# Ten of seventeen unrolled pipeline items of a two-layer cross-attention kernel rolled into two hardware loops

**Profiler page.** The page is one execution under the profiler, slowest core; times in us unless marked ns, Lnnn a source line. Parts: engine busy times, 40 slices in busy tenths (PEclk is TensorE's granted clock), DMA queues, the critical chain, the costliest instruction groups (busy, mean ns, idle before and its releaser), DMA issues.

```text
span 1510.6 us, 31453 instructions
## 1 busy us (share of the span) xinstructions
PE 1448.7 (96%) x10944; PEld 1392.7 (92%) x10944; DVE 1017.6 (67%) x1504; ACT 1075.5 (71%) x2353; POOL 1092.7 (72%) x953
## 2 busy tenths in 40 slices
PE   5899999999999999999999999999999999999973
PEld 4899999999999999999999999999999999999962
DVE  3456676767767676776767667676776766777663
ACT  3577777777777777777777777777777777777771
POOL 4377776768778776778878777676777867777783
PEclk9899999999999999999999999999999999999996
DMA  6477767667676768777678677667767666776742
GB/s 163 90 139 125 130 110 129 108 113 149 105 129 127 101 122 129 132 134 146 116 131 150 134 136 128 97 119 123 135 94 121 130 97 126 121 129 91 107 69 36
DMA packets 127947, 180.19 MB, mean 119 GB/s; under 512 B 30128, under 2 KB 83504, under 8 KB 127792
## 3 DMA queue, kind: packets, MB, share of 16 engines
q1 hardware_dynamic: 127792, 178.18, 67.7%
HBM read 49.30 MB, written 11.01 MB: 40 GB/s over the span
## 4 chain that ended last, share of the span: by engine, by line
PE 88%; SPq 2%; DMA 2%; ACT 2%; DVE 2%; POOL 1%; issue 1%; DVEq 0%; POOLq 0%; ACTq 0%
PE proj L467 15%; PE proj L468 15%; PE proj L469 15%; PE sc L554 11%; PE pv L569 10%; PE pv L570 9%; PE sc L535 6%; PE sc L536 6%; DMA q_stack<-stage_hi 2%; PE sc L543 2%; SPq L388 1%; DVE row_max L754 1%; DMA pv_wide<-pv_sb 1%; SPq L386 1%; ACT e_ring L687 1%
## 5 line engine op out<-in xcount | busy, mean ns | idle before, releaser
L878 POOL TENSOR_TENSOR e_lo<-e_ring,e_hi 125x448 fp32r<-125x448 f32 x768 | 923.1, 1220 | 317.1 <-ACT e_ring L687 270.7
L754 DVE TENSOR_REDUCE row_max<-sc 112x1 f32<-112x752 f32 x512 | 479.4, 936 | 305.8 <-PE sc L536 304.2
L684 ACT ACTIVATE e_hi<-sc 125x448 fp32r<-125x448 f32 x768 | 420.1, 547 | 115.7 <-PE pv L570 58.5
L687 ACT ACTIVATE e_ring<-sc 125x448 f32<-125x448 f32 x768 | 424.7, 553 | 0.0
L569 PE MATMUL pv<-e_hi,v_sb 125*65 125x224 f32 x1536 | 362.8, 270 | 4.0 <-POOL e_lo L878 3.1
L570 PE MATMUL pv<-e_lo,v_sb 125*65 125x224 f32 x1536 | 357.2, 266 | 0.0
L554 PE MATMUL sc<-q_stack,k_stack 128*125 128x224 f32 x1536 | 284.4, 278 | 7.3 <-ACT e_ring L687 6.7
L554 PEld LDWEIGHTS sc<-q_stack,k_stack 128*125 128x125 f32 x1536 | 236.0, 188 | 19.1 <-ACT e_ring L687 9.8
L467 PE MATMUL proj<-w_hi,c_hi 128*125 128x256 f32 x768 | 218.4, 284 | 14.4 <-POOL w_lo L867 14.3
L569 PEld LDWEIGHTS pv<-e_hi,v_sb 125*65 125x65 f32 x1536 | 210.6, 137 | 9.4 <-issue 6.0
L469 PE MATMUL proj<-w_lo,c_hi 128*125 128x256 f32 x768 | 217.2, 283 | 0.0
(11 more groups left out here) (79 smaller groups left out, 2277.2 us busy)
## 6 DMA issues: line engine op xcount, KB each, us to landing
k_stack<-stage_hi SPq DMA_DIRECT2D x256, 187.5 KB, 4.4
k_stack<-stage_lo SPq DMA_DIRECT2D x128, 187.5 KB, 4.9
raw<-in_ctx_t SPq DMA_DIRECT2D x62, 375.0 KB, 4.2
q_stack<-stage_hi SPq DMA_DIRECT2D x256, 56.0 KB, 4.3
pv_wide<-pv_sb SPq DMA_DIRECT2D x128, 112.0 KB, 2.7
raw<-in_w_pieces SPq DMA_DIRECT2D x28, 256.0 KB, 3.4
q_stack<-stage_lo SPq DMA_DIRECT2D x128, 56.0 KB, 4.0
pv_wide<-pv_sb SPq DMA_DIRECT2D x256, 28.0 KB, 3.7
```

The lines of the kernel that those rows point to most:

```text
L684: nc.scalar.activation(e_hi[:, c % 4, :], src, ACT.Exp, scale=SCALE).then_inc(e_hi_act, 1)
L687: nc.scalar.activation(e_ring[0:KEYS, c % 3, :], src, ACT.Exp, scale=SCALE).then_inc(exp_done, 1)
L754: nc.vector.tensor_reduce(row_max[0:QH, j // 2, qt, j % 2:j % 2 + 1], sc[0:QH, 0:2, 0:SPAN], AX.XY, ALU.max).then_inc(max_done, 1)
L878: nc.gpsimd.tensor_tensor(e_lo[:, c % 4, :], e_ring[0:KEYS, c % 3, :], f32(e_hi[:, c % 4, :]), ALU.subtract).then_inc(e_lo_pool, 1)
```

**Starting point.**

- time, median of 3 runs: 1512.26 us (1508.31 to 1512.57)
- profiled execution: 1512.26 us, span 1510.6 us
- TensorE matmuls: busy 1448.7 us (96%), 10944
- VectorE: busy 1017.6 us (67%), 1504
- ScalarE: busy 1075.5 us (71%), 2353
- GpSimd: busy 1092.7 us (72%), 953
- mean granted clock of TensorE: 0.986 of full speed

**Task.**

```python
def attention(query, key_value, Wq, Wk, Wv, W_o, biases, gamma, beta):
    Q = (query @ Wq.T + bq)       # 16 heads of 32
    K = (key_value @ Wk.T + bk)
    V = (key_value @ Wv.T + bv)
    scores = einsum('bhqd,bhkd->bhqk', Q, K) / sqrt(D_K)
    attn = softmax(scores, axis=-1)
    context = einsum('bhqk,bhkd->bhqd', attn, V)
    output = context @ W_o.T + b_o
    x = output + query
    return (x - mean(x)) / sqrt(var(x) + 1e-5) * gamma + beta

x = attention(x, ctx_1024, ...layer 0...)
x = attention(x, ctx_1024, ...layer 1...)
```

**Change tried.** The generator that hands each engine its items takes the engine as an argument. Items 0, 1, 7, 8, 9, 15 and the draining pass 16 stay written out, as they differ from their neighbours. Items 2 to 6 and items 10 to 14 become two hardware loops of five iterations on each of the five engines, with the item number in a register. Wait counts and DMA addresses inside the loops are expressions of that register; SyncE works out its values once at the head of an iteration (`snap`), the other engines where each wait stands.

```diff
--- before.py
+++ after.py
@@ -175,15 +175,23 @@
 
 
 
-    def items():
+    SEGMENTS = [(0, 1), (1, 2), (2, B - 1), (B - 1, B), (B, B + 1), (B + 1, B + 2), (B + 2, ITEMS - 1),
+                (ITEMS - 1, ITEMS), (ITEMS, ITEMS + 1)]
+
+    def items(engine):
 
         pj0, raw0 = 0, len(FIRST) // 2
-        for i in range(ITEMS + 1):
-            it = Item(i, i, pj0, raw0)
-            assert it.n_groups() % 2 == 0 and it.n_raw() % 2 == 0
-            pj0 += it.n_groups() // 2
-            raw0 += it.n_raw() // 2
-            yield it
+        for lo, hi in SEGMENTS:
+            probe = Item(lo, lo, 0, 0)
+            assert probe.n_groups() % 2 == 0 and probe.n_raw() % 2 == 0
+            n_pj, n_raw = probe.n_groups() // 2, probe.n_raw() // 2
+            if hi - lo == 1:
+                yield Item(lo, lo, pj0, raw0)
+            else:
+                with engine.Fori(lo, hi) as i:
+                    yield Item(i, lo, i * n_pj + (pj0 - lo * n_pj), i * n_raw + (raw0 - lo * n_raw))
+            pj0 += n_pj * (hi - lo)
+            raw0 += n_raw * (hi - lo)
 
     def pieces_of(it, g):
 
@@ -387,9 +395,9 @@
                 for r, part in ((0, 0), (DK, 1), (2 * DK, 0)):
                     sp.dma_start(f32(q_stack[r:r + DK, b, heads, :]), f32(q_stage[part][of, :])).then_inc(stack_loaded[pair], 16)
 
-            for it in items():
-
-                value = int
+            for it in items(sp):
+
+                value = (lambda v: v) if isinstance(it.i, int) else sp.snap
                 shifted = {g: value(it.i * (PAIRS * UNITS) + (g - 2) * PAIRS) for g in range(UNITS) if it.exists(g, 3)}
                 half_shifted = {g: value(it.i * (PAIRS * UNITS) + ((g - 2) * PAIRS + PAIRS // 2)) for g in range(UNITS) if it.exists(g, 2)}
                 if not it.tail:
@@ -591,7 +599,7 @@
                 mm.then_inc(proj_ready[bank], 1)
 
             pe.wait_ge(consts_loaded, 32)
-            for it in items():
+            for it in items(pe):
                 for g in range(UNITS):
                     u = it.i * UNITS + g
                     b = (g + 1) % 2
@@ -703,7 +711,7 @@
                 split_hi(n % 2, 16, kind, m, FIRST_AT[n])
             act.wait_ge(consts_loaded, 32)
             act.wait_ge(selectors_loaded, 16 * 2 * GROUP)
-            for it in items():
+            for it in items(act):
                 for g in range(UNITS):
                     u = it.i * UNITS + g
                     b = (g + 1) % 2
@@ -830,7 +838,7 @@
             for n, (kind, m) in enumerate(FIRST):
                 if n % 2 == 0:
                     split_lo(0, n // 2, kind, m, FIRST_AT[n])
-            for it in items():
+            for it in items(dve):
                 for g in range(UNITS):
                     u = it.i * UNITS + g
                     pieces = pieces_of(it, g)
@@ -913,7 +921,7 @@
             nc.gpsimd.memset(f32(v_sb[:, :, :, :, 2 * DK:VCOLS]), 1.0).then_inc(zeroed, 1)
             pool.wait_ge(zeroed, 4)
             nc.gpsimd.memset(eps[:, :], LN_EPS).then_inc(zeroed, 1)
-            for it in items():
+            for it in items(pool):
                 for g in range(UNITS):
                     u = it.i * UNITS + g
                     pieces = pieces_of(it, g)
```

**After the run.** Run time went up by 1.4%.

| | before | after |
|---|---|---|
| time, median | 1511.15 us (1508.31 to 1512.57, 4 runs) | 1531.46 us (1529.91 to 1535.28, 4 runs) |
| profiled execution | 1512.26 us, span 1510.6 us | 1534.03 us, span 1532.2 us |
| ratio | | 1.0141, 95% interval 1.0114 to 1.0167 |
| instructions executed | 31453 | 35418 |
| TensorE busy | 1448.7 us | 1457.6 us |

The change costs 20.3 us, 1.4%. The 3,965 extra instructions are register work, waits and branches, none of them counted as busy.

The account below looks back on a forecast made before the run. The prediction took TensorE to bound the kernel wherever the change acts. It added 14.4 us for eight back edges and nothing for register work to 1512.3, giving 1526.7, say 1526 us, range 1506 to 1572.

Parts of the forecast that it names:

- That TensorE bounds the kernel, and that other engines' costs count only where they make it wait: In the stretches the loops cover: TensorE busy 89.97 of 90 us; the other four engines have a quarter of each item free.
- That each jump back fetches its code again, because an item's body is far larger than one 16 KB packet: At the loops' back edges: some 690 matmuls and as many weight loads per item, so code is fetched again at each jump.
- The term of the sum, 1.8 us at each of eight back edges: At the eight back edges of the two loops: 1.8 us of code fetch exposed at each, 14.4 us in all.
- The landing time of one small transfer: Measure used for the fetch at a back edge: the smallest transfers land in 1.8 us (12 KB) and 2.4 us (64 KB).
- That register work hides behind running matmuls: Computed waits in the loops: up to 0.39 us per product step on TensorE, expected hidden, nothing added; upwards case 47 us.
- The way named to no slowdown: At back edges: TensorE's queued matmuls outlast the fetch, other engines' slack absorbs theirs; 1511 us, chance within 0.3% 0.29.

**Why the prediction was right in direction and near in size, and wrong in its mechanism.**

The main cause of the measured 20.3 us: ScalarE's loop over items 10 to 14 lay so that its 300 instructions touched a fourth 8 KB block of 128, and at each of its four back edges ScalarE stood 3.3 to 3.6 us for code that it had already run. With that one loop moved so that it begins at slot 64 of a 256-slot piece of ScalarE's code the kernel took 1514.96 us instead of 1531.46, and placed in the same way at slot 100 it took 1529.09 us. With ScalarE's other loop, over items 2 to 6, put at slot 100 and the one over items 10 to 14 at slot 64, the gaps moved to the first loop, and the kernel took 1535.78 us: slow where four blocks are touched, whichever loop it is. With those items written out on ScalarE alone it took 1512.19 us, against 1510.87 for the kernel before in the same comparison. That four blocks are what ScalarE holds is inferred from three against four blocks and five fetches an iteration; the place of the loop as the cause is shown. Two places of the second loop were forced; where exactly between slots 64 and 100 the cost sets in was not measured (by the theory behind slot 84, as 84 + 300 is 384).

The prediction said 1526 us, and slower. It reached that by steps of which some held.

- **That TensorE bounds the kernel, and that other engines' costs count only where they make it wait, held.** ScalarE's gap reached the end of the kernel because the row maxima's step behind it feeds TensorE's next scores: 12.5 us of waits in four pieces. It was ScalarE's gap, though; the prediction laid the price on TensorE.
- **That each jump back fetches its code again, because an item's body is far larger than one 16 KB packet, failed.** This is the step that was wrong. The first loop moved no instruction packet in 348 us on any engine, its windows were as full as before, and its periods (89.3 to 89.6 us) were not longer than the 89.5 to 89.9 of the kernel before. TensorE's body is about 1,560 instructions, 100 KB at 64 bytes each, and it ran both loops without fetching it again. So one packet was no measure of what an engine keeps: TensorE kept a body some six packets long, while on ScalarE the place of a body of 300 instructions decided. The Trainium skill, Advanced Engine Details and Errata, section ISA Cache, gives 128 KB for TensorE and 32 KB for the others, with lines of 256 instructions, only two of them, and calls this configurable per engine. The sizes agree with these traces: 100 KB stayed on TensorE, and the four blocks inferred for ScalarE make 32 KB. The lines do not: packets on the others' queue are 8 KB, and slots 64 and 100 differ although the body lies in two pieces of 256 from both; the measurement decides, for blocks of 128 on ScalarE here.
- **The term of the sum, 1.8 us at each of eight back edges, was wrong in count and in price, and came near by chance.** It was four back edges, of one engine, and each cost 4.7 to 5.7 us by the item periods. The landing time of one small transfer was too small a measure for it. ScalarE's first instruction behind the branch came after 4.7 us, against 0.25 us in the first loop, whose body stayed in the engine, though in three of the four gaps only one 8 KB packet moved on its queue: at the second it started 2.2 us after the branch, took 0.9 us, and ScalarE went on 1.6 us later. Of the 3.3 to 3.6 us for which ScalarE stood idle, TensorE waited 3.1 to 3.2. The Trainium skill, Runtime: NRT & Kernel Launch, section Instruction fetch mechanics, says that a taken branch whose target is not among the pages held must fetch it before going on; the gaps and the packets agree.
- **What was left out of the term: the clock.** After each wait of about 3 us TensorE's granted clock was 0.50 for 3.4 or 6.8 us. The longer stretch made an item 1.0 us longer than the shorter one. With the loop at slot 100 one of the four gaps was followed by no half clock, and that item took 92.1 us, 3.3 more than the 88.8 without a gap; so the wait itself is some 3.3 us of an item's 4.7 to 5.7, and the clock the rest.
- **That register work hides behind running matmuls held.** With ScalarE's second loop written out, all the computed waits of the other four engines in both loops left 1512.19 us and 693 matmuls in a 90 us window.
- **The way named to no slowdown, that nothing shows because queued matmuls and slack cover it, is what happened at all back edges but ScalarE's four.** But there was no fetch to be covered: the bodies stayed in their engines.

What stays open: about 4 us of the run with the second loop at slot 64. One entry into the moved loop over its padding cost a single TensorE wait of 1.8 us, and the item with it took about 91 us, against 88.7 in the kernel before. The rest is not shown; items near the change of layer vary in length from kernel to kernel (one took 91.9 to 96.0 us).

**What to carry to other kernels.**

Before rolling unrolled items into a hardware loop, count each engine's instructions in the body and compare them with what that engine can hold; a body that stayed was free here on all five engines, its computed waits included. Near the limit the place of the loop's head decides, and it shifts with every instruction ahead of it, so fix it where the body lies in the fewest blocks, and look for instruction packets inside the loop's stretch of the trace: on the queue that serves ScalarE 0 and 2 moved in two loops that were free, 20 in the one that was not. A gap called "issue" at a fixed period just behind a back edge, on an engine that is only 70% busy, is the sign to look for.

**What was not expected of the hardware.**

- Moving a loop's head from slot 64 to slot 100, with not one instruction of the body changed, took 14.1 us (1514.96 to 1529.09). The step fits blocks of 128 instructions, the 8 KB packets of ScalarE's queue; TensorE's code comes in 16 KB.
- The stall stands at the branch, though the timeline shows two more activations (0.55 and 0.57 us) behind the branch's record. They are the old iteration's last step, issued before it; the new iteration's first instruction comes 4.7 us after the branch.
- A back edge whose body stayed costs little: with ScalarE's loop at slot 64, or its items written out, the chain shows 0.82 us of issue at some back edges and none at others, with TensorE busy 89.8 to 90.0 us of 90.
- A single TensorE wait of about 3 us was followed by half clock for 3.4 or 6.8 us. One gap of 3.35 us (slot 100, at 1189 us) was followed by none, and that period was 92.1 us instead of 93.4 to 94.7.
